# Splitting VectorE's 672- and 952-column instructions with two SBUF inputs into two half-width instructions in a four-layer graph network kernel

### Which function is being tuned?

```python
x = _layernorm(x + L0(x, edge_index, edge_weight))
x = _layernorm(x + L1(x, edge_index, edge_attr_40, edge_weight, node_type_119, node_vec, ...))
x = _layernorm(x + L2(x, src, dst, edge_weight, weight, bias))
x = _layernorm(x + L3(x, edge_index, W, b))
# each layer: gather x rows by an index of the edge, scale them (L1: by a gate MLP and
# a product of type embeddings), segment_sum over the other index, then
# L0: the sums; L1: h + sums/clip(tot), norm, *gamma + beta; L2: sums @ weight + bias;
# L3: degree-normalised sums of (x @ W), self loops included, + b
```

### What does the change do?

A helper issues an instruction once for each half of the chunk (7 of 14 rows, 336 of 672 columns; the one-hot comparison of 952 columns in two of 476). The two halves have no wait between them, and the second carries the signal. In the first three node norms all such instructions with two SBUF inputs are split; those that read PSUM, the reductions and the final norm are left whole, and so are the edge instructions of 384 and 392 columns.

```diff
+            def in_two(k, issue):
+                issue(slice(0, k // 2))
+                return issue(slice(k // 2, k))
 hot:
-                dve.tensor_tensor(onehot[:, 0:k, :], type_iota..., types..., ALU.is_equal).then_inc(s_hot, 1)
+                in_two(k, lambda h: dve.tensor_tensor(onehot[:, h, :], ..., types[:, h, :]..., ALU.is_equal)).then_inc(s_hot, 1)
 centre:
+                if k == C:
+                    in_two(k, lambda h: dve.scalar_tensor_tensor(dev[:, h, :], over(mean[:, h], HALF), -1.0 / D, row[:, h, :], ALU.mult, ALU.add))\
+                        .then_inc(ready, 1)
 rescale, of a chunk:
+                    step(in_two(k, lambda h: dve.tensor_tensor(dev[:, h, :], agg[:, h, :], over(fac[:, h], HALF), ALU.mult)))
+                    in_two(k, lambda h: dve.tensor_tensor(dev[:, h, :], dev[:, h, :], row[:, h, :], ALU.add)).then_inc(ready, 1)
 bulk, layer 3, sum:
+                        step(in_two(C, lambda h: dve.tensor_tensor(dev[:, h, :], row[:, h, 0:D], row[:, h, AGG:W2], ALU.add)))
+                        in_two(C, lambda h: dve.tensor_tensor(dev[:, h, :], dev[:, h, :], row[:, h, W2:W3], ALU.add)).then_inc(b_dev[u], 1)
 bulk, norm of layer 2, norm of layers 1 and 3, norm2, take weight:
+                    in_two(C, lambda h: dve.tensor_tensor(dev[:, h, :], dev[:, h, :], over(std[:, h], HALF), ALU.mult)).then_inc(b_input[u], 1)
+                        in_two(C, lambda h: dve.tensor_tensor(to[:, h, :], dev[:, h, :], over(std[:, h], HALF), ALU.mult)).then_inc(signal, 1)
+                    in_two(C, lambda h: dve.tensor_tensor(o[:, h, 0:D], sq[:, h, :], over(std[:, h], HALF), ALU.mult)).then_inc(bulk_out[u], 1)
+                    in_two(C, lambda h: dve.tensor_tensor(o[:, h, :], o[:, h, :], dev[:, h, :], ALU.add)).then_inc(bulk_out[u], 1)
```

More of the change, by code:

```diff
@@ L1215, in hot @@
                     dve.wait_ge(s_window, WINDOW_OF[HOTS[n - 1]] + 1)
-                dve.tensor_tensor(onehot[:, 0:k, :],
-                                  type_iota[:, :].rearrange("p (a n) -> p a n", a=1).to_broadcast([P, k, TYPES]),
-                                  types.to_broadcast([P, k, TYPES]), ALU.is_equal).then_inc(s_hot, 1)
+                in_two(k, lambda h: dve.tensor_tensor(
+                    onehot[:, h, :], type_iota[:, :].rearrange("p (a n) -> p a n", a=1).to_broadcast([P, h.stop - h.start, TYPES]),
+                    types[:, h, :].to_broadcast([P, h.stop - h.start, TYPES]), ALU.is_equal)).then_inc(s_hot, 1)
             def variance(squared, n, sq, var, ready):
@@ L1236, in centre @@
                 step(dve.reduce_sum(mean, row, AX.X))
-                dve.scalar_tensor_tensor(dev, over(mean, k), -1.0 / D, row, ALU.mult, ALU.add).then_inc(ready, 1)
+                if k == C:
+                    in_two(k, lambda h: dve.scalar_tensor_tensor(dev[:, h, :], over(mean[:, h], HALF), -1.0 / D, row[:, h, :], ALU.mult, ALU.add))\
+                        .then_inc(ready, 1)
+                else:
+                    dve.scalar_tensor_tensor(dev, over(mean, k), -1.0 / D, row, ALU.mult, ALU.add).then_inc(ready, 1)
             def rescale(tot, agg, row, dev, fac, k, ready, free=None):
@@ L1242, in rescale @@
                 step(dve.reciprocal(fac, fac))
-                ins = dve.tensor_tensor(dev, agg, over(fac, k), ALU.mult)
                 if free:
-                    ins.then_inc(free[0], 1)
+                    dve.tensor_tensor(dev, agg, over(fac, k), ALU.mult).then_inc(free[0], 1)
                     dve.wait_ge(*free)
+                    dve.tensor_tensor(dev, dev, row, ALU.add).then_inc(ready, 1)
                 else:
-                    step(ins)
-                dve.tensor_tensor(dev, dev, row, ALU.add).then_inc(ready, 1)
+                    step(in_two(k, lambda h: dve.tensor_tensor(dev[:, h, :], agg[:, h, :], over(fac[:, h], HALF), ALU.mult)))
+                    in_two(k, lambda h: dve.tensor_tensor(dev[:, h, :], dev[:, h, :], row[:, h, :], ALU.add)).then_inc(ready, 1)
             def edge(layer, b, stage):
@@ L1364, in bulk @@
                         step(dve.reciprocal(fac, fac))
-                        step(dve.tensor_tensor(dev, row[:, :, 0:D], row[:, :, AGG:W2], ALU.add))
-                        dve.tensor_tensor(dev, dev, row[:, :, W2:W3], ALU.add).then_inc(b_dev[u], 1)
+                        step(in_two(C, lambda h: dve.tensor_tensor(dev[:, h, :], row[:, h, 0:D], row[:, h, AGG:W2], ALU.add)))
+                        in_two(C, lambda h: dve.tensor_tensor(dev[:, h, :], dev[:, h, :], row[:, h, W2:W3], ALU.add)).then_inc(b_dev[u], 1)
                     else:
@@ L1373, in bulk @@
                     inverse(std, b_std[u], n)
-                    dve.tensor_tensor(dev, dev, over(std, C), ALU.mult).then_inc(b_input[u], 1)
+                    in_two(C, lambda h: dve.tensor_tensor(dev[:, h, :], dev[:, h, :], over(std[:, h], HALF), ALU.mult)).then_inc(b_input[u], 1)
                 elif stage == "norm":
@@ L1382, in bulk @@
                     to, signal = (dev, b_input[u]) if layer == 3 else (o, bulk_out[u])
-                    dve.tensor_tensor(to, dev, over(std, C), ALU.mult).then_inc(signal, 1)
+                    if layer == 4:
+                        dve.tensor_tensor(to, dev, over(std, C), ALU.mult).then_inc(signal, 1)
+                    else:
+                        in_two(C, lambda h: dve.tensor_tensor(to[:, h, :], dev[:, h, :], over(std[:, h], HALF), ALU.mult)).then_inc(signal, 1)
                 elif stage == "take gamma":
@@ L1390, in bulk @@
                     inverse(std, b_std[u], n + 1, free)
-                    dve.tensor_tensor(o[:, :, 0:D], sq, over(std, C), ALU.mult).then_inc(bulk_out[u], 1)
+                    in_two(C, lambda h: dve.tensor_tensor(o[:, h, 0:D], sq[:, h, :], over(std[:, h], HALF), ALU.mult)).then_inc(bulk_out[u], 1)
                 elif stage == "take weight":
@@ L1398, in bulk @@
                     dve.wait_ge(s_taken, m + 1)
-                    dve.tensor_tensor(o, o, dev, ALU.add).then_inc(bulk_out[u], 1)
+                    in_two(C, lambda h: dve.tensor_tensor(o[:, h, :], o[:, h, :], dev[:, h, :], ALU.add)).then_inc(bulk_out[u], 1)
             for layer, kind, k, stage in ORDERS["DVE"]:
```

### Where does the old version spend its time?

How to read it: one execution, slowest core, us unless ns; L and a number is a source line. 1 busy time by engine, 2 the same in 40 slices (tenths; PEclk the granted TensorE clock), 3 DMA queues, 4 the chain that set the end, 5 groups by cost and what they waited for, 6 DMA issues and landing times. The chain is left out here.

```text
span 2847.8 us, 40999 instructions
## 1 busy us (share of the span) xinstructions
PE 1823.9 (64%) x14520; PEld 1268.9 (45%) x14520; DVE 1589.1 (56%) x3208; ACT 1358.0 (48%) x2634; POOL 2109.7 (74%) x1582
## 2 busy tenths in 40 slices
PE   5778888886654544552686777787577666777400
PEld 2445444443322222321575665666455555565300
DVE  3221011113756655665786787778556666666499
ACT  4544444445544444543464555555444444444243
POOL 6788888877778777876788888887788888788500
PEclk9999999999655555555565566556555555555555
DMA  8645454545766665665699998999865555555499
GB/s 284 163 93 105 97 114 87 117 84 137 226 173 177 197 167 158 195 195 121 119 124 95 123 104 108 115 122 105 146 164 145 147 148 147 146 147 150 100 396 372
DMA packets 384293, 434.99 MB, mean 153 GB/s; under 512 B 266730, under 2 KB 293162, under 8 KB 383578
## 3 DMA queue, kind: packets, MB, share of 16 engines
q1 hardware_dynamic: 86874, 271.57, 28.5%
q0 software_dynamic: 137984, 49.47, 23.6%
q10 hardware_dynamic: 159232, 111.32, 16.9%
HBM read 224.78 MB, written 228.40 MB: 159 GB/s over the span
## 5 line engine op out<-in xcount | busy, mean ns | idle before, releaser
L1053 PE MATMUL ps<-key_bits 17*128 17x512 bf16 (+3 forms) x784 | 339.3, 502 | 230.3 <-ACT key_bits L866 117.1
L877 ACT ACTIVATE same<-ps,less 128x512 bf16<-128x512 f32 (+1 forms) x686 | 424.4, 650 | 118.1 <-PE ps L1053 97.6
L785 POOL DMA_INDIRECT sums<-to_add,src_to x196 | 326.9, 1668 | 97.7 <-issue 82.0
L785 POOL DMA_INDIRECT sums<-to_add,dst_to x196 | 328.7, 1677 | 75.8 <-issue 62.8
L785 POOL DMA_INDIRECT table<-to_add,src_to x196 | 324.7, 1657 | 75.5 <-issue 55.6
L785 POOL DMA_INDIRECT table<-to_add,dst_to x196 | 321.4, 1640 | 71.0 <-issue 60.8
L1012 PE MATMUL ps<-parts,same 128*128 128x49 bf16 (+1 forms) x5880 | 264.9, 215 | 152.0 <-ACT parts L916 108.8
L1012 PEld LDWEIGHTS ps<-parts,same 128*128 128x128 bf16 x5880 | 255.8, 118 | 176.0 <-ACT parts L916 111.6
L1089 PE MATMUL ps<-wide,turned 96*128 96x96 f32 x1176 | 257.0, 401 | 77.3 <-ACT turned L851 60.7
L1089 PEld LDWEIGHTS ps<-wide,turned 96*128 96x128 f32 x1176 | 240.0, 307 | 102.8 <-ACT turned L851 80.0
L760 POOL DMA_INDIRECT rows<-table,src_i x196 | 204.3, 1043 | 64.2 <-issue 55.2
(11 more groups left out here) (165 smaller groups left out, 3541.0 us busy)
## 6 DMA issues: line engine op xcount, KB each, us to landing
table<-bulk_rows SPq DMA_DIRECT2D x56, 1015.0 KB
bulk_rows<-table SPq DMA_DIRECT2D x56, 1015.0 KB
table<-nodes ACTq DMA_DIRECT2D x8, 2548.0 KB
bulk_rows<-table SPq DMA_DIRECT2D x56, 364.0 KB
sums<-bulk_rows SPq DMA_DIRECT2D x56, 343.0 KB
bulk_rows<-sums SPq DMA_DIRECT2D x56, 343.0 KB
table<-bout ACTq DMA_DIRECT2D x56, 343.0 KB
sums<-bulk_rows SPq DMA_DIRECT2D x56, 336.0 KB
```

The lines of the kernel that those rows point to most:

```text
L785: pool.indirect_dma_start(out=to, out_offset=bass.IndirectOffsetOnAxis(ap=key[:, t:t + 1], axis=0), in_=to_add[:, gg % STAGED, k * width:( ...
L877: act.activation(same[:, gg % SAME, first:first + n], filled[:, 0:n], ACT.Relu, bias=less_16[:, :]).then_inc(s_emptied, 1)
L1053: last = pe.matmul(to[:, at:at + n], lhsT=key_bits[:, gg % 2, j * P:(j + 1) * P], rhs=key_bits[:, gg % 2, 0:n], start=True, stop=True)
```

### What were the times without the change?

| | before |
|---|---|
| time, median of 3 runs | 2838.44 us (2838.02 to 2841.71) |
| the profiled execution: its own time, its span | 2849.62 us, 2847.8 us |
| GpSimd busy | 2109.7 us (74%), 1582 instructions |
| TensorE busy | 1823.9 us (64%) |
| VectorE busy | 1589.1 us (56%), 3208 instructions |
| ScalarE busy | 1358.0 us (48%) |
| GpSimd's last indirect DMA issued | 2692.4 us |
| VectorE busy from 1100 to 1700 us | 411.0 of 600 us |

### Faster or slower?

New time over old: 0.9914, so faster.

| | before | with the change |
|---|---|---|
| time, median | 2840.07 us (4 runs) | 2816.01 us (4 runs, 2810.64 to 2819.23) |
| the profiled execution: its own time, its span | 2849.62 us, 2847.8 us | 2817.4 us, 2815.6 us |
| GpSimd busy | 2109.7 us | 2074.5 us |
| VectorE busy | 1589.1 us, 3208 instructions | 1632.0 us, 3818 instructions |
| GpSimd's last add begins | 2692.4 us | 2658.5 us |

The ratio is 0.9914, 95% interval 0.9895 to 0.9932: 24 us faster, with 19 to 30 us in the interval. The two profiled executions lie 32 us apart, as that of before was 9.6 us above its median.

What follows compares the result with a forecast made beforehand. The prediction took GpSimd to bound the kernel where the change acts. Shorter waits behind split instructions save 23 us, less 5 us for longer VectorE chains: 18 us, so 2820 us, range 2800 to 2843.

Steps and rivals of the forecast that it cites:

- GpSimd bounds the kernel where the change acts: GpSimd's calls and the issue before each make 2580 us of the 2692 us in which it issues; VectorE 56% busy.
- It waits only for the instruction under way and gets in between two that follow without a gap: GpSimd's calls beside VectorE's two-SBUF-input instructions: a gather took 1.31 us, not 0.94, delayed until VectorE's next instruction.
- The strongest way to the other side: GpSimd waits through both halves, 0.86 us in place of 0.78: 60 us become about 73, 2856 us; chance of slower 0.13.
- VectorE gets 95 us more busy time, mostly in its idle time: On VectorE, 610 more instructions at about 0.155 us fixed each, about 95 us, most falling into its idle time.
- The delays: 0.07 us a call, 80 us in the last three layers, 60 of them behind the instructions that are split: GpSimd's 1176 adds and gathers lose 0.07 us each, 80 us; three quarters, 60 us, belongs to the split instructions.
- Halves leave 61% of it, a saving of 23 us: Behind split instructions, two halves of 0.43 us in place of one of 0.78 leave 61% of 60 us, saving 23.
- 5 us given back by longer VectorE chains: New GpSimd waits on longer VectorE chains take 5 us off the saving, leaving 18 us.

Runs made afterwards that it cites:

- four parts: The changed kernel with each split instruction issued in four parts instead of two halves, 1220 instructions more than with halves; 2808.88 us, ratio 0.9861 to the kernel before.

### Why was the prediction right, and which of its terms were off?

The main cause of the 24 us: GpSimd, whose calls follow one another with little idle time, loses time at the start of an indirect DMA call when VectorE is in an instruction with two SBUF inputs, until that instruction is nearly over (0.74 us into one of 672 columns, whose record lasts 0.86). Halving the instructions of 672 and 952 columns cut the delays of all calls from 116.1 to 80.9 us, which is GpSimd's busy time falling from 2109.7 to 2074.5 us; behind the instructions that were split they fell from 79.0 to 41.5 us. With the 672-column instructions left whole and as long (853 ns), but with one SBUF input each (the second operand left out), the kernel was 58 us faster than before (0.9795, interval 0.9773 to 0.9817) and the delays were 52.8 us. Calls that began under 672-column additions and multiplications with one input in PSUM lost nothing (35 calls, 0.05 us in all). With the reductions and the instructions that read PSUM halved instead, the delays stayed at 118.8 us and the time fell by only 7 us (0.9974, 0.9961 to 0.9987).

- **GpSimd bounds the kernel where the change acts.** Right. Its calls took 35.2 us less, its last add begins 33.9 us earlier, and the span is 32.2 us shorter.
- **It waits only for the instruction under way and gets in between two that follow without a gap.** Right. A gather that began 0.07 us into a pair of halves lost 0.31 us, not the 0.8 us to the pair's end. With four parts, one that began 0.26 us into them lost 0.19 us. The strongest way to the other side, a wait through both halves that would have given 2856 us, didn't happen. The Trainium skill, SBUF — State Buffer, section SBUF: two separate sides, says that of a VectorE instruction with two SBUF inputs and a GpSimd instruction that reads SBUF, the one that starts first keeps the shared ports for its whole instruction. By VectorE's side the trace agrees nearly: a call is delayed by 0.74 us less the offset at which it began, in an instruction of 0.86 us. By GpSimd's side it doesn't: its call of 1.55 us held VectorE back by 0.07 us at most.
- **VectorE gets 95 us more busy time, mostly in its idle time.** The size was wrong: it was 43 us (1589.1 to 1632.0). The step that failed is the 0.155 us of fixed cost per added instruction. It is read from durations, and the second of two instructions without a wait between them starts some 0.08 us before the first one's record ends: a half lasts 0.506 us alone, a pair 0.93 us and not 1.01, and the whole 0.86. A split costs 0.07 us. As this was off the path, the time didn't suffer.
- **The delays: 0.07 us a call, 80 us in the last three layers, 60 of them behind the instructions that are split.** Both too small: they were 97 us, with 79 behind those instructions. The step that failed is the working: the means of 1.668 us for adds and 1.046 for gathers lie 0.088 and 0.076 us above the undisturbed 1.58 and 0.97 that were set against them, which is 0.082 us a call and 96 us over 1176 calls, not 0.07 and 80. The rows and baselines were good: the means over all calls of the three layers are 1.667 and 1.035 us, and undisturbed calls at the same places would average 1.573 and 0.967. The share behind the split instructions was 81%, not three quarters.
- **Halves leave 61% of it, a saving of 23 us.** They left 53% (41.5 of 79.0 us). The forecast took the wait to end where the next instruction can start, 0.78 us into a whole one and 0.43 into a half; the calls went on 0.04 us or so sooner, at 0.74 and 0.38, and two times 0.38 squared is 53% of 0.74 squared. But the edge instructions of 384 and 392 columns, not split, delayed calls by 20.3 us instead of 15.6; the net saving is 32 us in the last three layers and 3 in the first, where the comparisons were split.
- **5 us given back by longer VectorE chains.** In the profiled execution, GpSimd's other waits rose only from 105 to 106 us. That cost is real at four parts, where they rose to 124 us.

The forecast of 18 us (2820) is thus near the 24 us measured (2816) by a right mechanism, but in part by luck: the saving behind the split instructions was 37.5 us where 23 were forecast, while longer delays behind the edge instructions, for which the forecast had no term, took 4.7 us back. The profiled executions put the saving at 32 us and the medians at 24 (19 to 30 by the interval). The profiled one of before was 9.6 us above the median of its four runs; 13 later runs of the same kernel had a median of 2846.06 us and reached from 2841.5 to 2856.75, so such a time isn't rare, and the 24 us are known to a few microseconds only. Halving the reductions and the instructions that read PSUM, which GpSimd doesn't wait for, also gave 7 us that its trace doesn't explain; whether a part like that is in the 24 us is open.

### What carries over to other kernels?

Where GpSimd's own calls set the time and VectorE works beside it, read the spread of GpSimd's call durations: minimum and mean of one kind (1.552 and 1.668 us here) tell roughly what is lost to the start of each call, and which VectorE instructions lie under the long ones. Shorter VectorE instructions with two SBUF inputs, at 0.07 us a split, or a form with one SBUF input or one in PSUM, give it back, as long as VectorE has idle time. Stop when the chains that feed GpSimd get late: four parts cut 25 us more of delay than two, but GpSimd's last call came only 7 us earlier in the profiled executions.

### What did the runs show of the hardware?

- An indirect DMA call of GpSimd needs what VectorE holds only at its start. Before, 439 of the 672-column instructions with two SBUF inputs in the last three layers began inside a GpSimd call, later than its first 0.06 us or so, and all lasted 0.86 us. The 38 that began within about 0.05 us of the call's start lasted 0.89 us on average, 0.93 at most. So GpSimd's 1.55 us call held VectorE back by 0.03 us on average and 0.07 at most, which isn't a hold for the whole call. Which of the two waits turned on some 0.05 us: in the first scene below VectorE had begun 0.04 us before the call (2618.475 and 2618.517 us) and was the one held back; in the second it had begun 0.05 us before it (2447.706 and 2447.754), and the call took 1.66 us in place of an undisturbed 0.98.

```profile
2618.47 0.93 DVE L1383 TENSOR_TENSOR bdev<-bdev,bstd 128x672 f32<-128x672 f32 x1
2618.52 1.55 POOL L785 DMA_INDIRECT sums<-to_add,dst_to  x1 [0.30 <-issue]
...
2447.71 0.86 DVE L1399 TENSOR_TENSOR bout<-bout,bdev 128x672 f32<-128x672 f32 x1
2447.75 1.66 POOL L760 DMA_INDIRECT rows<-table,src_i  x1 [0.31 <-issue]
```

- The Trainium skill, SBUF — State Buffer, section Who interferes with whom, infers that `tensor_tensor` doesn't stall descriptor generation, as it takes only the shared read interface. Here GpSimd's indirect DMA calls did wait behind it, by up to 0.69 us each behind those of 672 columns; the measurement decides, for indirect DMAs. It also says that reductions on trn2 never contend; the trace agrees: in the kernel with one SBUF input 351 calls began 0.05 to 0.74 us into a 672-column reduction and lost 1.2 us in all.
- TensorE's granted clock is worth a few microseconds of the time at most here. The two kernels' pages, before and after, in slices of a fortieth of the span (busy tenths of TensorE, then its granted clock):

```profile
PE   5778888886654544552686777787577666777400
PEclk9999999999655555555565566556555555555555
```

```profile
PE   5778888886655544553587878787677776687400
PEclk9655555555555555555565555556565555655555
```

TensorE was as busy in the first slices of both, and fell from 2.4 to 1.2 GHz near 720 us before the change and near 80 us after it (with short returns), and the changed kernel was the faster even so. Thirteen runs of the kernel before, between which nothing was changed, bound what the clock does: six with a mean clock of 0.66 to 0.67 had a median of 2845.6 us, seven with 0.55 to 0.57 one of 2849.5, and both groups spread over more than that difference.
